# The new state of a GRU as n + z (h - n) on VectorE alone

**Profile.** The page is one execution under the profiler, slowest core; times in us unless marked ns, Lnnn a source line. Parts: engine busy times, 40 slices in busy tenths (PEclk is TensorE's granted clock), DMA queues, the critical chain, the costliest instruction groups (busy, mean ns, idle before and its releaser), DMA issues.

```text
span 1180.7 us, 17241 instructions
## 1 busy us (share of the span) xinstructions
PE 1140.5 (97%) x5604; PEld 817.3 (69%) x5604; DVE 878.0 (74%) x2032; ACT 702.1 (59%) x1278; POOL 537.7 (46%) x574
## 2 busy tenths in 40 slices
PE   8889999999999999999999999999999999998997
PEld 6665677767777676776777777777677766775554
DVE  6967877688777888687885987778886877845545
ACT  6645664757557565575656666475655756544543
POOL 1535553346633376334652366333763336522432
PEclk9999999999999999999999999999999999999999
DMA  9235200252004510054001620035200440000000
GB/s 316 76 108 191 77 1 1 75 185 80 1 1 134 165 41 1 1 174 148 18 2 36 207 80 18 1 93 176 72 2 1 141 127 1 1 1 18 1 1 19
DMA packets 41064, 82.42 MB, mean 70 GB/s; under 512 B 4880, under 2 KB 23312, under 8 KB 40976
## 3 DMA queue, kind: packets, MB, share of 16 engines
q1 hardware_dynamic: 40832, 81.31, 21.7%
q10 hardware_dynamic: 144, 0.00, 0.0%
HBM read 77.11 MB, written 4.19 MB: 69 GB/s over the span
## 4 chain that ended last, share of the span: by engine, by line
PE 74%; DVE 13%; ACT 4%; issue 4%; DMA 4%; POOL 1%; SPq 0%; DVEq 0%; ACTq 0%; POOLq 0%
PE bank L889 18%; PE bank L702 8%; PE bank L706 8%; PE bank L703 8%; PE bank L710 7%; PE bank L756 6%; PE bank L746 6%; PE bank L751 6%; DVE adjT_lo L1233 2%; DVE stats L1186 1%; DMA xb<-in_x_dram 1%; DMA out_dram<-xb 1%; PE bank L826 1%; PE bank L822 1%; PE bank L823 1%
## 5 line engine op out<-in xcount | busy, mean ns | idle before, releaser
L1454 POOL TENSOR_TENSOR gru_work<-gru_work,h 128x512 f32<-128x512 f32 x80 | 105.3, 1316 | 256.2 <-ACT gru_work L1123 256.2
L889 PE MATMUL bank<-edges,gn_hi 128*128 128x512 fp8e4 x640 | 165.9, 382 | 1.0 <-ACT gn_hi L1138 0.9
L889 PE MATMUL bank<-edges,gn_lo 128*128 128x512 fp8e4 x640 | 164.7, 380 | 0.2 <-DVE gn_lo L1317 0.2
L1420 POOL TENSOR_TENSOR rstd<-vareps,neghalf 128x4 f32<-128x4 f32 (+1 forms) x90 | 94.3, 1048 | 97.7 <-DVE vareps L1196 96.4
L746 PE MATMUL bank<-adjT_hi,fn_hi 128*128 128x512 f32 x384 | 121.6, 398 | 2.5 <-ACT fn_hi L1039 1.6
L756 PE MATMUL bank<-adjT_lo,fn_hi 128*128 128x512 f32 x384 | 119.6, 393 | 1.2 <-DVE adjT_lo L1233 1.0
L751 PE MATMUL bank<-adjT_hi,fn_lo 128*128 128x512 f32 x384 | 119.4, 392 | 0.0
L889 PEld LDWEIGHTS bank<-edges,gn_lo 128*128 128x128 f16 x640 | 62.2, 98 | 77.3 <-DVE gn_lo L1317 2.9
L1112 ACT ACTIVATE s_hi<-bank 128x512 fp32r<-128x512 f32 x80 | 47.8, 598 | 113.3 <-PE bank L889 112.6
L1462 POOL TENSOR_TENSOR h_lo<-h,h_hi 128x512 fp32r<-128x512 f32 x80 | 104.3, 1304 | 6.7
L702 PE MATMUL bank<-s_hi,w_hi 128*128 128x512 f32 x240 | 105.7, 440 | 0.0
(11 more groups left out here) (153 smaller groups left out, 2708.4 us busy)
## 6 DMA issues: line engine op xcount, KB each, us to landing
adj_rows<-in_adj_dram SPq DMA_DIRECT2D x64, 512.0 KB, 3.6
adj_cols<-in_adjT_dram SPq DMA_DIRECT2D x58, 512.0 KB, 4.2
xb<-in_x_dram SPq DMA_DIRECT2D x16, 256.0 KB, 4.1
out_dram<-xb SPq DMA_DIRECT2D x16, 256.0 KB, 2.9
adj_cols<-in_adj_diag_dram SPq DMA_DIRECT2D x7, 512.0 KB, 4.6
hid<-in_adjT_dram SPq DMA_DIRECT2D x2, 512.0 KB, 9.1
adj_rows<-in_adjT_dram SPq DMA_DIRECT2D x1, 512.0 KB, 6.4
sig_or_convT<-in_adjT_dram SPq DMA_DIRECT2D x1, 512.0 KB, 10.0
```

Of the source, the lines that this page charges most:

```text
L889: last = pe.matmul(P_S[c][:, :], piece[:, m, :], edges[:, g % 2, m, half(c)], start=(part == 0 and m == 0 and piece is gn_hi), stop=(part ...
L1420: pool.tensor_tensor(rstd[i][:, ts], vareps[i][:, ts], neghalf[:, ts], ALU.pow).then_inc(rstd_done[i], 1)
L1454: pool.tensor_tensor(z_t[:, c, :], z_t[:, c, :], h[:, half(c)], ALU.mult).then_inc(old_part_done, 1)
```

**Timings so far.**

| | before |
|---|---|
| time, median of 3 | 1184.7 us |
| profiled execution, its own time | 1182.48 us |
| its span | 1180.7 us |
| TensorE matmul busy | 1140.5 us (97%) |
| VectorE busy | 878.0 us (74%) |
| ScalarE busy | 702.1 us (59%) |
| GpSimd busy | 537.7 us (46%) |
| chain that ended last | PE 74%, DVE 13%, ACT 4%, issue 4%, DMA 4%, POOL 1% |

**Reference program.**

```python
def _gru_cell(m, h, w_ih, w_hh, b_ih, b_hh):
    gi = m @ w_ih.T + b_ih
    gh = h @ w_hh.T + b_hh
    i_r, i_z, i_n = jnp.split(gi, 3, axis=-1)
    h_r, h_z, h_n = jnp.split(gh, 3, axis=-1)
    r = jax.nn.sigmoid(i_r + h_r)
    z = jax.nn.sigmoid(i_z + h_z)
    n = jnp.tanh(i_n + r * h_n)
    return (1.0 - z) * n + z * h
A = (adj != 0).astype(x.dtype)
h = x
for l in range(weight.shape[0]):                    # 5 steps
    m = jnp.einsum('bnd,de->bne', h, weight[l])
    agg = jnp.einsum('bij,bid->bjd', A, m)
    h = _gru_cell(agg, h, w_ih, w_hh, b_ih, b_hh)
return h * mask[..., None]
```

**Patch.** Before, ScalarE computes 1 - z as a second sigmoid (with negated input), GpSimd computes z h, VectorE computes (1 - z) n and then the sum. After, VectorE computes h - n, then z (h - n), then n + z (h - n), per step and half. The wait of the last of them on the state's low part (h_lo_done) is new, since the state is overwritten there; waits of TensorE on 1 - z become waits on z. The lists of all five engines are new, in head, order and tail; the stages in them are the same but for 1-z and GpSimd's zh, which are gone, zn, which becomes hn and zd, and TensorE's small filling matmuls (warm) in the head of the first graph, 40 calls where there were 37.

```diff
-            def one_minus_z(g, s, c):
-                i = 2 * s + c
-                act.wait_ge(gate_done, nth(gate_done, g, 4 * i + 3))
-                act.wait_ge(rhn_done, nth(rhn_done, g, i + 1))
-                act.activation(r_t[:, c, :], P_Z[:, :], ACT.Sigmoid, bias=col(NEG_BZ), scale=-1.0
-                               ).then_inc(keep_done, 1)
...
-            def new_part(g, s, c):
+            def old_less_new(g, s, c):
+
                 i = 2 * s + c
                 dve.wait_ge(n_done, nth(n_done, g, i + 1))
-                dve.wait_ge(keep_done, nth(keep_done, g, i + 1))
-                dve.tensor_tensor(n_t[:, c, :], n_t[:, c, :], r_t[:, c, :], ALU.mult
-                                  ).then_inc(new_part_done, 1)
+                dve.wait_ge(h_new, nth(h_new, g, i + 1))
+                dve.tensor_tensor(r_t[:, c, :], h[:, half(c)], n_t[:, c, :], ALU.subtract
+                                  ).then_inc(less_done, 1)
+
+            def kept(g, s, c):
+                i = 2 * s + c
+                dve.wait_ge(rz_done, nth(rz_done, g, 2 * i + 2))
+                dve.wait_ge(less_done, nth(less_done, g, i + 1))
+                dve.tensor_tensor(r_t[:, c, :], r_t[:, c, :], z_t[:, c, :], ALU.mult
+                                  ).then_inc(kept_done, 1)
 
             def new_state(g, s, c):
                 i = 2 * s + c
-                dve.wait_ge(new_part_done, nth(new_part_done, g, i + 1))
-                dve.wait_ge(old_part_done, nth(old_part_done, g, i + 1))
-                dve.tensor_tensor(h[:, half(c)], n_t[:, c, :], z_t[:, c, :], ALU.add).then_inc(h_new, 1)
+                dve.wait_ge(kept_done, nth(kept_done, g, i + 1))
+                dve.wait_ge(h_lo_done, nth(h_lo_done, g, i + 1))
+                dve.tensor_tensor(h[:, half(c)], n_t[:, c, :], r_t[:, c, :], ALU.add).then_inc(h_new, 1)
...
-            def old_part(g, s, c):
-                pool.wait_ge(rz_done, nth(rz_done, g, 2 * (2 * s + c) + 2))
-                pool.tensor_tensor(z_t[:, c, :], z_t[:, c, :], h[:, half(c)], ALU.mult
-                                   ).then_inc(old_part_done, 1)
-
```

More of the change, by code:

```diff
@@ L24 @@
     "0 x 0, 0 x 1, 0 cols 0, 0 cols 1, 0 cols 2, 0 cols 3, 0 cols 4, 0 cols 5, 0 cols 6, 0 cols 7",
[5 rows of a table removed]
[5 rows of a table added]
 ]
 SP_ORDER = [
[3 rows of a table removed]
[3 rows of a table added]
 ]
 SP_TAIL = [
-    "7 rows 4, 7 diag, 7 rows 5, 5 store 1, 7 rows 6, 6 mask, 7 rows 7, 6 store 0, 6 store 1",
+    "7 rows 4, 7 rows 5, 7 diag, 7 rows 6, 7 rows 7, 5 store 1, 6 mask, 6 store 0, 6 store 1",
     "7 mask, 7 store 0, 7 store 1",
@@ L564, in adj_preln_kernel @@
         n_done = sem("n_done", 2 * L)
-        keep_done = sem("keep_done", 2 * L)
-        new_part_done = sem("new_part_done", 2 * L)
-        old_part_done = sem("old_part_done", 2 * L)
+        less_done = sem("less_done", 2 * L)
+        kept_done = sem("kept_done", 2 * L)
         h_turned = sem("h_turned", 2 * L)
@@ L934, in gate_zh @@
                 pe.wait_ge(h_hi_done, nth(h_hi_done, g, i + 1))
-                pe.wait_ge(keep_done, nth(keep_done, g, i))
+                pe.wait_ge(rz_done, nth(rz_done, g, 2 * i))
                 product(P_Z[:, :], w(O_HH + D), state(c), True, False,
@@ L954, in state_turn @@
                 else:
-                    pe.wait_ge(keep_done, nth(keep_done, g, 2 * s + 2))
+                    pe.wait_ge(rz_done, nth(rz_done, g, 4 * s + 4))
                 turn(P_T[c], [h[:, (c * TC + j) * P:(c * TC + j + 1) * P] for j in range(TC)]
@@ L1165, in _ @@
                 "turn1": y1_hi, "conv": conv_bias, "h0n": h0_nodes_hi, "h0T": h0,
-                "agg": arrived_hi, "r": sig_r, "z": sig_z, "1-z": one_minus_z, "n": tanh_n,
+                "agg": arrived_hi, "r": sig_r, "z": sig_z, "n": tanh_n,
                 "hT": nodes_hi, "weights": weights_hi, "b1": b1_rows})
@@ L1409, in _ @@
                 "convT": conv_add, "h0n": h0_nodes_lo, "agg": arrived_lo, "rhn": r_times_hn,
-                "narg": n_arg, "zn": new_part, "h": new_state, "hT": nodes_lo,
+                "narg": n_arg, "hn": old_less_new, "zd": kept, "h": new_state, "hT": nodes_lo,
                 "eps": eps_matrix, "weights": weights_lo,
@@ L1470, in _ @@
             run(POOL_HEAD, POOL_ORDER, POOL_TAIL, {"power": norm_power, "adj": add_eps, "skip": add_skip, "rms": rms_power,
-                             "silu": silu, "split": split_state, "zh": old_part})
+                             "silu": silu, "split": split_state})
 def kernel(**inputs):
```

**Outcome.** The kernel now needs 1.8% more time.

The changed kernel takes 1205.94 us (three runs, 1205.94 to 1208.7), against 1184.7 us before: ratio 1.0185, 95% interval 1.0162 to 1.0208, so 21.2 us slower.

What follows compares the result with a forecast made beforehand. TensorE was taken to set the pace for most of the run, with the step chain bare only in graph 7. 1184.7 us + 1.3 (graph 7) - 1 (new lists) = 1185.0 us, range 1179.5 to 1190.5.

Steps and rivals of the forecast that it cites:

- TensorE sets the pace in the middle, so relief of ScalarE and GpSimd is worth less than a microsecond per graph: From 480 to 620 us TensorE is busy 139.23 us; work leaving ScalarE and GpSimd gains under a microsecond per graph.
- VectorE rises to at most 83% of the middle, and some comes back where GpSimd no longer works beside it: From 480 to 620 us, VectorE's 109.73 us gains 6.9, at most 83%; products overlap GpSimd less often.
- Therefore VectorE's longer chain does no harm there: the chain is bare only in graph 7: Step chain bare only in graph 7, TensorE busy 124.84 of 140 us there; nothing counted for the middle graphs.
- Graph 7 takes 1.3 us more: Graph 7: four steps at about +0.15 us give +0.6 us, the last step +0.7 us; together +1.3 us.
- The new lists win about 1 us: Few idle microseconds in middle and head: new lists win back part or lose as much; put at -1 us.
- The way to the slower side: VectorE serves the splits of the next graph's matmuls late behind the longer state chain, 0.8 us per graph, 1190 us: VectorE serves the next graph's splits late; TensorE stalls some 0.8 us per graph, 1190 us; chance of slower 0.31.

**Why the prediction was wrong.**

The main cause, outright: the change puts a third VectorE operation of 0.69 us between the tanh and the new state, and TensorE waits for that state and for what VectorE does behind it, in the interleaved graphs too. With the lists unchanged that operation costs 35.8 us (1187.5 us where the multiplication by z is left out, so with two operations, and 1223.3 us with all three). TensorE's waits show it, over the whole kernel with three operations in unchanged lists (us in total, times, longest):

```profile
PE bank L705 <- DVE h L1348: 24.9, 28, 4.1
...
PE bank L751 <- DVE adjT_lo L1221: 8.7, 9, 1.4
```

With two operations in the same lists the waits for the state are 6.1 us in all, and none for the adjacency's low part is listed; the kernel before has 7.6 and 1.0 us. The new lists take 17.3 us of it back, but they have waits of their own: with two operations they cost 13.1 us (1187.5 to 1200.6 us). What is left of both is the 21.2 us.

In the changed kernel itself the two can't be kept apart by place. Its seven periods take 999.4 us, and with the multiplication by z left out they still take 998.9 us, where the kernel before took 978.5 us. So in the new lists the middle is slow with two operations as with three, and only graph 7 gets 5.0 us back. The waits for the state do fall, from 12.4 to 3.3 us in all, but others grow in their place. The sum along one way: 1184.7 to 1187.5 (+2.8, work taken off ScalarE and GpSimd; beside it the kernel before took 1185.9 us, ratio 1.0015, 0.9999 to 1.0031, so this term may be nothing), to 1200.6 (+13.1, lists), to 1205.9 (+5.4, third operation in the new lists, 5.0 of it in graph 7). Along the other it is +2.8, +35.8 for the operation and -17.3 for the lists. Both are measured; neither alone is "the" price, since the two depend on each other.

Point by point:

- *TensorE sets the pace in the middle, so relief of ScalarE and GpSimd is worth less than a microsecond per graph.* Right. The kernel that drops 1 - z and z h and keeps two operations, in the old lists, took 1187.5 us against 1185.9 for the kernel before beside it.
- *VectorE rises to at most 83% of the middle, and some comes back where GpSimd no longer works beside it.* The numbers were right: 114.5 us of graph 4's 142.6 us is 80%, and the product fell from 846 to 691 ns. The Trainium skill's GPSIMD Engine Reference, in Specifications, says that GpSimd's way into SBUF is shared with VectorE and that instructions of VectorE with two SBUF inputs contend; the trace agrees, with 1.24 us for a product beside GpSimd and 0.69 us alone.
- *Therefore VectorE's longer chain does no harm there: the chain is bare only in graph 7.* **This is the step that failed**: nothing was counted for the interleaved graphs, and their seven periods grew by 20.9 us. The share over 140 us says nothing of the stretches where TensorE waits. At the end of graph 4 the state of step 4, statistics, the next graph's adjacency and edges stand in one queue, as the timeline of the changed kernel shows:

```profile
813.26 0.68 DVE L1327 TENSOR_TENSOR gru_work<-bank,gru_work 128x512 f32<-128x512 f32 x1
813.86 1.22 DVE L1222 TENSOR_TENSOR adjT_lo<-adj_cols,adjT_hi 128x1024 fp32r<-128x1024 f32 x1
814.99 0.69 DVE L1217 TENSOR_SCALAR edges<-adj_rows 128x1024 fp8e4<-128x1024 f32 x1
815.59 0.87 DVE L1175 BATCH_NORM_STATS2 stats<-xb 128x6 f32<-128x128 f32 x4
816.38 0.67 DVE L1335 TENSOR_TENSOR gru_work<-h,gru_work 128x512 f32<-128x512 f32 x1
817.16 0.69 DVE L1342 TENSOR_TENSOR gru_work<-gru_work 128x512 f32<-128x512 f32 x1
817.88 0.69 DVE L1349 TENSOR_TENSOR h<-gru_work 128x512 f32<-128x512 f32 x1
```

  and TensorE stands behind it, between its last transpose of the norm and that of the state:

```profile
816.89 0.60 PE L706 MATMUL bank<-ident,ca 128*128 128x128 f32 x4
818.63 0.66 PE L706 MATMUL bank<-ident,h 128*128 128x128 f32 x4 [1.14 <-DVE h L1349]
```

  Almost without a gap VectorE goes from the tanh's input at 813.26 to the state at 818.57, 5.31 us, where it took 4.17 us before (801.34 to 805.51). The tanh had ended at 815.33, but in VectorE's list edges and statistics stand ahead, and h - n began at 816.38. Three operations of which only two stand behind the tanh, in unchanged lists, took 1196.3 us and so gave 26.9 of the 35.8 us back: it is mostly the place in the chain and less the load. How full VectorE is just ahead of a wait doesn't tell it either. In the 25 us that end graph 4 it was busy 22.46 us before (90%), where TensorE lost nothing, 23.86 us in the changed kernel (95%), and 22.26 us (89%) in the kernel with three operations in the unchanged lists, the slowest of all, where TensorE waited 1.4 us in that very stretch:

```profile
807.00:832.00 25.00, 23.62 (x114) 17.64 (x112) 22.26 (x50) 15.31 (x24) 6.96 (x9) 1.00 0.55 177
```

- *Graph 7 takes 1.3 us more.* Right in kind, too small: it took 3.1 us more. Each step grew by 0.36 us, not 0.15. In one step the second half's tanh came 0.12 us later, behind the first half's longer chain, for which nothing had been counted, and from that tanh to the state it took 0.24 us more (1141.37 to 1144.33 us against 1120.40 to 1123.12). The last step grew by 1.05 us, not 0.7; and the last transposes ran at a lower clock (0.45 us), which is told below.
- *The new lists win about 1 us.* Wrong in both directions. They win 17.3 us for the changed arithmetic (1223.3 to 1205.9) and lose 13.1 us for one that has two operations. That the old lists fit the old arithmetic within 2.1 us of stalls per graph was in the profile, as TensorE's 139.23 busy of 140 us; it was read as slack that does not matter, while a chain that is one operation longer broke it.
- *The way to the slower side: VectorE serves the splits of the next graph's matmuls late behind the longer state chain, 0.8 us per graph, 1190 us.* In part what came, with the size wrong by five: 4.1 us in graph 4. With all three operations in unchanged lists TensorE did wait in graph 4, 1.4 us once for the low part of the next graph's adjacency, and 1.9 us in three waits for the state itself. In the changed kernel no wait for the next graph's adjacency is left in graph 4; the largest is for the state (1.30 us), and the next two are for ScalarE (0.95 and 0.62 us).

What stays open is why a middle graph takes 142 to 143 us in the new lists with two operations as with three, and with two, three or four stages moved. A wait taken away came back at another place each time; a wait of VectorE for the load of x was seen in one kernel and not shown to be the cause. VectorE's load alone is not what holds it: with two operations in the new lists VectorE was busy 107.33 us of the 140 us from 480 to 620, less than the 109.73 us of the kernel before, and graph 4 took 142.8 us all the same.

**What to carry to other kernels.**

Where other engines, each with a fixed list, feed a TensorE that is 99% busy, count what an operation adds between its input and the matmul that waits for it, in each stage and not only in the bare one; an operation of 0.69 us, 80 times, cost 35.8 us here, and 8.8 us when it stood ahead of the last input. A busy share doesn't show it, neither over a period (79% before, 80% after) nor over the 25 us ahead of a wait (90% without a wait, 89% with one); the time from an operation's input to the matmul that waits does. Lists and arithmetic have to be judged together: the new lists took back 17.3 us for three operations and cost 13.1 us for two. And work taken off engines that TensorE doesn't wait for was worth nothing here, so it is no payment for a longer chain.

**What the runs showed of the hardware beyond that.**

The last four transposes of the state took 1.11 us in the changed kernel and 0.66 us before. Timeline of TensorE, then the windows of the same kernel (the granted clock stands before the last two numbers):

```profile
1199.16 1.11 PE L706 MATMUL bank<-ident,h 128*128 128x128 f32 x4 [4.12 <-DVE h L1349]
```

```profile
1190.00:1195.00 5.00, 4.95 (x22) 3.56 (x22) 3.98 (x8) 2.10 (x3) 0.00 (x0) 1.00 0.00 0
1195.00:1200.00 5.00, 0.88 (x5) 0.71 (x4) 3.17 (x6) 0.72 (x1) 0.00 (x0) 0.82 0.19 56
1200.00:1204.00 4.00, 0.27 (x2) 0.00 (x0) 1.13 (x4) 0.00 (x0) 0.00 (x0) 0.50 0.22 66
```

TensorE had been idle for 4.12 us and the granted clock fell from 1.00 to 0.50, that is from 2.4 to 1.2 GHz, ahead of the transposes; the 0.82 is the mean of a stretch with both. The Trainium skill, in TensorE: Matmul & The Clock Gate, Part 1, says that the clock is passed at either half or full rate; the trace agrees, with 0.50 in the last window. Before, it had been idle for 3.32 us and the same transposes ran at the full rate. The lower clock thus cost 0.45 us on top of the chain's own length. The idle time alone doesn't decide it: with z h made ahead of the tanh, in unchanged lists, TensorE had been idle for 3.38 us, hardly longer than before, and the transposes took 1.11 us too.

```profile
1189.45 1.11 PE L705 MATMUL bank<-ident,h 128*128 128x128 f32 x4 [3.38 <-DVE h L1349]
```

A second thing: VectorE's comparison that makes the edges has one SBUF input, and it too fell, from 864 to 736 ns in the mean, with GpSimd less busy (537.7 to 439.6 us), though its form is the same. The trace of the kernel before shows why. Its 64 comparisons are either short, 52 of at most 0.70 us, or long, ten of 1.66 to 1.81 us and two in between, and none beside which GpSimd ran nothing is over 0.70 us. Five of the ten stand beside GpSimd's z h, which the change took away, as here at 567 us:

```profile
567.35 1.79 DVE L1228 TENSOR_SCALAR edges<-adj_rows 128x1024 fp8e4<-128x1024 f32 x1
567.29 1.29 POOL L1454 TENSOR_TENSOR gru_work<-gru_work,h 128x512 f32<-128x512 f32 x1
```

After the change only two comparisons take over 1.5 us. So GpSimd's two-input work delays this operation as it does the products: of the 80 products before, 27 took over 0.9 us and none that ran without GpSimd took over 0.70 us; after, none of the 80 took over 0.9 us.
